# Weighing V for eight heads in one run on TensorE, a ring of six transposed copies, and two mLSTM tiles in shared room (8 cores)

## The chip, the cores and the metric

The kernel runs on one Trainium2 chip, on all 8 of its cores. Each core gets the same program and its own order of the eight batch elements; nothing is exchanged between cores. The metric is the device time of the slowest core in microseconds (us). Engines are named as in the profile: PE is TensorE's products, PEld its weight loads, DVE VectorE, ACT ScalarE, POOL GpSimd, SP the engine that issues the DMAs.

## The reference, cut to what matters

x is [8, 256, 128]. The decoder has two layers. Each of the three steps of a layer is computed from a layer norm and added to x.

```python
x = x + rnn(layernorm(x))                     # gated linear recurrence, 256 channels
x = x + cross_attention(layernorm(x), ctx)    # 16 heads of 8, bias -log(distance) * |scale|
x = x + moe(layernorm(x))                     # 8 experts, top 2, capacity over all 8 x 256 tokens
x = x + linear_attention(layernorm(x))        # gated, 16 heads of 8, scanned over time
x = x + mlstm(layernorm(x), ctx)              # 4 heads of 32
x = x + moe_gelu(layernorm(x))                # 8 experts, top 2, with biases

# cross attention
scores = einsum('bhqd,bhkd->bhqk', q, k) - log(dist + 1e-9) * |scale|
out    = einsum('bhqk,bhkd->bhqd', softmax(scores), v) @ Wo.T + bo
# mlstm: ig, fg are [B, 4, S]; cums = cumulative sum of log_sigmoid(fg)
log_D = cums[t] - cums[s] + ig[s]  (s <= t);  D = exp(log_D - max log_D)
```

The capacity of an expert depends on the choices of all tokens ahead, so each core computes the first layer's recurrence, attention and routing for all eight batch elements, and everything behind that for its own element alone.

## The kernel before, in words

**Slots.** The eight elements are eight slots k; slot 0 is the core's own. A slot of the attention has 16 units: two tiles of 128 queries by eight pairs of heads. For one unit and its two heads PE forms scores (`scores`, L1037, bf16 from `qr`, `kr` in bank 3 or 4), DVE adds the bias and takes the minimum (L1572, into `mix` and `mneg`), ACT forms the exponentials `prob` (L787), PE turns four 128 x 128 pieces (`turn_probs`, L1056, bank 5 or 6), and ACT or, for units 0 and 1 of a slot, DVE copies them to `pT` (L774, L1555). `weigh` (L1078) then multiplies them by V from `v_pad` into bank 7 (VALUE). Each of its products has 32 columns of weights at one of four groups of columns (`tile_position`), and 128 tokens stream through it. After the last unit of a slot ACT copies bank 7 to `value` (L803), PE spreads it by heads (L1111), and DVE divides by the sums.

**Runs of weighing.** Before the change one call of `weigh` takes a quad: two units, four heads, and both tiles of 128 keys. The program has 8 products for it; the trace records each FP32 product with its weight load twice, so a run of `weigh` shows as x16 there. In the trace `weigh` is x1024 in all, 64 runs.

```python
for kt in range(NT):
    for h in range(4 * t, 4 * t + 4):
        ...
        last = nc.tensor.matmul(bank[VALUE][g * GROUP:(g + 1) * GROUP, to:to + P], window,
                                pT[:, unit % PT_RING, tok(NT * j + kt)], start=first, stop=kt == NT - 1,
                                tile_position=(0, g * GROUP), skip_group_check=True)
last.then_inc(pv_done.sem, 1)
```

**The order.** Every engine's program is a set of lanes (opening, `rnn`, `proj`, `attention`, `outcome`, `own_route`, `first_moe`), written as generators that yield a position counted in slots; `together` always takes the lane with the least position. Round u of the attention lane on PE is: scores of unit u + 2, `weigh` if one is due, transposes of unit u - 2. A quad is due when (u - 4) % 2 is 1, for the units u - 5 and u - 4. The other lanes put projections of the next slots (L916, L924, L938, L942, L1020, L1021), the recurrence's output (L933) and the first five experts (L1160, L1141) between rounds.

**What a step waits for.** Scores wait for the bias of two units before (`s_biased`); transposes for `p_ready` and for the copy of two units before (`pT_act`, `pT_dve`); `weigh` for the copies of its units, and the first of a slot for `v_ready` and `value_ready`. A copy waits for `p_turned`, and from the ring's length on for the run that reads the place it writes (`pv_done`). ACT's copy of `value` waits for the slot's last run.

**The recurrence in a slot.** ACT forms three gates (L711), DVE the candidate (L1413), the input (L1508) and two scans over time (L1513); PE then forms the output (L933), and the layer norm for the attention of two slots on comes behind it.

**Keys and queries.** POOL and DVE cut them in three bf16 parts; they go to DRAM and back into `kr`, `qr` on SP's queue (L483, L486, L494).

**The mLSTM's rows.** After the attention and the MoE of the first layer, `middle` runs the linear attention and the mLSTM. Its tile `u36` [36, 256] holds two sets of rows that PE turns (L1288), `umax_t` [128, 256] the running maximum that PE spreads (L1291). POOL clears both in the opening (`set_buffers`, L579, L580), together with four clears ahead of them and `chosen` behind.

**Tiles that are done early.** `attn` [128, 2, 16, 8] and `attnT` [128, 256] are written and read in slot 0's outcome alone, up to `attn_y`.

Of the kernel before, what the change touches and what calls it, by code (L numbers as in the profile page):

```python
# [21 lines left out]
P = 128  # L22
# [17 lines left out]
QUADS = UNITS // 2  # L40
HID_RING = 3

SC_RING, PROB_RING, PT_RING, V_RING = 4, 4, 5, 3
# [73 lines left out]
def decoder(nc, a, out):  # L117
    with ExitStack() as ctx:
# [3 lines left out]
        def sig(name, per):  # L122
            return Signal(nc, ctx, name, per)
# [24 lines left out]
        umax_t = sb("umax_t", [P, S])  # L148
# [112 lines left out]
        ig, fsum, fmin, fabs, fln, fcum, _, _ = (rows[:, i] for i in range(8))  # L261
        umax = umax_t[0:MH, :]
        u36 = sb("u36", [36, S])
# [32 lines left out]
        values_centred = ctx.enter_context(nc.semaphore("values_centred"))  # L296
        counting_set = ctx.enter_context(nc.semaphore("counting_set"))
# [42 lines left out]
        pv_done = sig("pv_done", QUADS)  # L340
# [115 lines left out]
        CONSTS, BUFFERS, PREPARED, LATER_OPS = 4, 7, 4, 8  # L456
# [110 lines left out]
        def _(pool):  # L567
# [5 lines left out]
            def set_buffers():  # L573
# [5 lines left out]
                nc.gpsimd.memset(u36[:], 0.0).then_inc(buffers_set, 1)  # L579
                nc.gpsimd.memset(umax_t[:], 0.0).then_inc(buffers_set, 1)  # L580
# [82 lines left out]
            def middle():  # L663
                yield 0.0
                inverse_root(3, 0)
                yield 0.14
# [29 lines left out]
        def _(act):  # L696
# [72 lines left out]
            def attention():  # L769
                def turned_copy(unit):  # L770
                    act.wait_ge(p_turned.sem, unit + 1)
                    if unit >= PT_RING:
                        act.wait_ge(pv_done.sem, (unit - PT_RING) // 2 + 1)
# [24 lines left out]
            def outcome(k):  # L798
                yield out_at(k, 0.02)
                act.wait_ge(pv_done.sem, pv_done.at(k, QUADS))  # L800
# [99 lines left out]
        def _(pe):  # L900
# [122 lines left out]
            def attention():  # L1023
# [35 lines left out]
                def weigh(quad):  # L1059

                    k, q = divmod(quad, QUADS)
                    qt, t = divmod(q, H // 4)
# [5 lines left out]
                    wait_copied(2 * quad)  # L1068
                    wait_copied(2 * quad + 1)
                    for kt in range(NT):  # L1070
                        for h in range(4 * t, 4 * t + 4):
                            r, g, m = SPOT[h]
                            unit, j = 2 * quad + (h % 4) // 2, h % 2
# [12 lines left out]
                for unit in range(ALL_UNITS + WEIGH_LAG):  # L1086
# [4 lines left out]
                    if WEIGH_LAG < unit and (unit - WEIGH_LAG) % 2 == 1:  # L1091
                        weigh((unit - WEIGH_LAG) // 2)
# [116 lines left out]
            def middle():  # L1209
# [73 lines left out]
                pe.wait_ge(buffers_set, BUFFERS)  # L1283
# [67 lines left out]
        def _(dve):  # L1351
# [166 lines left out]
            def proj(k):  # L1518
# [7 lines left out]
                if k >= V_RING:  # L1526
                    dve.wait_ge(pv_done.sem, pv_done.at(k - V_RING, QUADS))
# [22 lines left out]
            def attention():  # L1550
                def turned_copy(unit):
                    dve.wait_ge(p_turned.sem, unit + 1)
                    if unit >= PT_RING:
                        dve.wait_ge(pv_done.sem, (unit - PT_RING) // 2 + 1)
# [169 lines left out]
            def middle():  # L1724
# [53 lines left out]
                link(nc.vector.tensor_tensor_scan(fcum, fmin, fln, 0.0, ALU.add, ALU.subtract))  # L1778
# [178 lines left out]
```

## Time and profile before

| | us |
|---|---|
| three runs | 345.19, 346.3, 346.8 |
| median | 346.3 |
| profiled execution, its own time | 348.29 |
| its span (slowest core) | 346.6 |
| PE, DVE, ACT, POOL busy in it | 311.4, 233.9, 244.4, 69.6 |

The span runs from the first to the last instruction of the slowest core, core 4. A group's busy time counts overlapping instructions once, so PE's busy time has the drain of each product in it, as far as the profile models it.

### The profile page before, as it was taken

The page shows a single profiled execution, that of the slowest core. Times are in us where ns is not written, and L with a number is a line of the kernel's source. Part 1 is how long each engine was busy: PE and PEld are TensorE (multiplying, and loading weights), DVE is VectorE, ACT ScalarE, POOL GpSimd, SP SyncE. Part 2 cuts the span into 40 slices and gives each one's busy share as a digit, 9 for nine tenths or more (in the row PEclk, how much of TensorE's full clock was granted, in tenths as well). Part 3 has the DMA queues.
Part 4 walks back from the last instruction along what each step waited for, and adds up shares of the span by engine and source line. Part 5 has one row for each costly group of instructions (what it writes and reads, how often), then busy time and mean ns, then how long its engine had stood idle before and what let it go on. Part 6 is the DMA issues. An engine that isn't in the chain of part 4 may idle for free.

```text
span 346.6 us, 8399 instructions; the slowest of 8 cores (341.2 to 346.6 us)
## 1 busy us (share of the span) xinstructions
PE 311.4 (90%) x2821; PEld 250.9 (72%) x2821; DVE 233.9 (68%) x973; ACT 244.4 (71%) x560; POOL 69.6 (20%) x95
## 2 busy tenths in 40 slices
PE   2884986799999999999999999999998898988996
PEld 1673764577677777787787787778876686777996
DVE  3463675638998987989996988776672685554212
ACT  1774485779999989989989988998893250405451
POOL 5141141214224114115026014000000040130000
PEclk9998798879999999999999999999999999999999
DMA  6456116953923813912502602684040000000000
GB/s 188 150 175 151 26 39 140 208 178 73 223 59 113 209 33 84 223 48 61 139 3 61 140 2 62 144 237 124 2 122 3 0 0 0 2 0 2 2 2 15
DMA packets 26679, 29.83 MB, mean 86 GB/s; under 512 B 2876, under 2 KB 21700, under 8 KB 25428
## 3 DMA queue, kind: packets, MB, share of 16 engines
q1 hardware_dynamic: 26636, 29.29, 33.4%
q8 instruction: 23, 0.38, 0.5%
q14 instruction: 20, 0.16, 0.2%
HBM read 24.95 MB, written 4.33 MB: 84 GB/s over the span
## 4 chain that ended last, share of the span: by engine, by line
PE 60%; DVE 12%; DMA 9%; issue 8%; ACT 7%; SPq 2%; POOL 1%; DVEq 0%; POOLq 0%; ACTq 0%
PE bank L1056 12%; PE bank L1141 8%; PE bank L1078 7%; PE bank L1037 5%; PE bank L924 5%; PE bank L1327 4%; ACT prob L787 4%; DMA kr<-bounce_k 3%; PE bank L1160 3%; DMA bounce_k<-qk_p 2%; PE bank L911 2%; DVE mix L1572 2%; PE bank L916 2%; PE bank L933 2%; DVE mix L1413 1%
## 5 line engine op out<-in xcount | busy, mean ns | idle before, releaser
L787 ACT ACTIVATE prob<-mix,mneg 128x256 f32<-128x256 f32 x256 | 120.4, 510 | 15.2 <-DVE mneg L1572 15.1
L1572 DVE CUSTOM_DVE_ANT_0 mix<-bank,nb 128x256 f32<-128x256 f32 x256 | 97.2, 418 | 25.5 <-PE bank L1037 20.8
L1056 PE MATMUL bank<-rnn_pack,prob 128*128 128x128 f32 x512 | 82.6, 285 | 0.1
L774 ACT COPY pT<-bank 128x512 f32<-128x512 f32 x112 | 65.0, 580 | 9.9 <-PE bank L1056 9.4
L1056 PEld LDWEIGHTS bank<-rnn_pack,prob 128*128 128x128 f32 x512 | 58.8, 144 | 15.3 <-issue 12.4
L1037 PE MATMUL bank<-kr,qr 72*128 72x256 bf16 x256 | 50.6, 280 | 3.4 <-DMA kr<-bounce_k 2.5
L1078 PE MATMUL bank<-pT,v_pad 128*32 128x128 f32 x1024 | 42.1, 283 | 3.1 <-ACT pT L774 2.9
L1078 PEld LDWEIGHTS bank<-pT,v_pad 128*32 128x32 f32 x1024 | 24.7, 110 | 19.0 <-issue 11.4
L1037 PEld LDWEIGHTS bank<-kr,qr 72*128 72x128 bf16 x256 | 24.9, 101 | 10.6 <-DMA kr<-bounce_k 2.8
L1141 PE MATMUL bank<-w_down,hid 128*128 128x128 f32 x256 | 31.2, 276 | 0.0
L911 PE MATMUL bank<-idle_zeros 128*128 128x256 f32 x120 | 29.9, 398 | 1.0 <-ACT y_exp L834 1.0
L1141 PEld LDWEIGHTS bank<-w_down,hid 128*128 128x128 f32 x256 | 30.2, 192 | 0.5
L924 PE MATMUL bank<-n_rnn_xnT,rnn_pack 128*128 128x256 f32 x96 | 29.4, 418 | 1.1 <-ACT n_rnn_xnT L703 1.1
L911 PEld LDWEIGHTS bank<-idle_zeros 128*128 128x128 f32 x120 | 22.8, 197 | 4.6 <-ACT y_exp L834 1.1
L711 ACT ACTIVATE mix<-bank,b_rnn_half 128x256 f32<-128x256 f32 x48 | 20.8, 474 | 5.2 <-PE bank L924 5.1
L893 ACT ACTIVATE hid<-bank,later_pack 128x256 f32<-128x256 f32 x32 | 13.1, 476 | 11.9 <-PE bank L1327 11.7
L1572 DVE DVE_READ_ACCUMULATOR2_ANT mneg<- 128x1 f32 x256 | 21.2, 83 | 0.0
L924 PEld LDWEIGHTS bank<-n_rnn_xnT,rnn_pack 128*128 128x128 f32 x96 | 17.6, 211 | 3.4 <-ACT n_rnn_xnT L703 1.7
L631 POOL TENSOR_TENSOR mix<-mix,qk_p 128x512 f32<-128x512 f32 x7 | 8.1, 1163 | 54.9 <-DVE qk_p L1545 54.9
L933 PE MATMUL bank<-wd_rnn,mix 128*128 128x128 f32 x64 | 10.0, 304 | 10.0 <-DVE mix L1513 9.7
L1850 DVE SCALAR_TENSOR_TENSOR x_e<-bank,gate,x_e 128x128 f32<-128x128 f32 x16 | 4.9, 347 | 20.2 <-PE bank L1141 20.2
L703 ACT COPY n_rnn_xnT<-bank 128x256 f32<-128x256 f32 x10 | 3.8, 378 | 18.9 <-PE bank L916 18.9
(269 smaller groups left out, 451.1 us busy)
## 6 DMA issues: line engine op xcount, KB each, us to landing
kr<-bounce_k SPq DMA_DIRECT2D x24, 192.0 KB
w_up<-in_w_up SPq DMA_DIRECT2D x8, 512.0 KB, 8.6
w_down<-in_w_down SPq DMA_DIRECT2D x8, 512.0 KB, 10.6
qr<-bounce_q SPq DMA_DIRECT2D x21, 192.0 KB
nb<-in_dist SPq DMA_DIRECT2D x8, 256.0 KB, 5.5
bounce_k<-qk_p SPq DMA_DIRECT2D x8, 192.0 KB, 2.5
bounce_q<-qk_p SPq DMA_DIRECT2D x7, 192.0 KB, 2.1
later_pack<-in_later_pack SPq DMA_DIRECT2D x1, 1028.5 KB
```

The costliest lines, as they stand in the source:

```text
L711: ins = nc.scalar.activation(dst[:, e], gate_bank(k, g)[:, e * S:(e + 1) * S], ACT.Tanh, bias=b_rnn_half[:, g * EH + e:g * EH + e + 1], sc ...
L774: nc.scalar.copy(pT[:, unit % PT_RING], bank[TURN + unit % 2][:]).then_inc(pT_act.sem, 1)
L787: last = nc.scalar.activation(prob[:, unit % PROB_RING, j], sc[:, unit % SC_RING, j], ACT.Exp, scale=-1.0, bias=mneg[:, k % 2, col:col + 1])
L911: nc.tensor.matmul(bank[idle][:, 0:S], idle_zeros[:, 0:P], idle_zeros[:], start=True, stop=True)
L924: ins = nc.tensor.matmul(gate_bank(k, g)[:, half(e)], w_rnn[:, c * P:(c + 1) * P], n_rnn.xnT[:], start=True, stop=True)
L933: last = nc.tensor.matmul(bank[RNN][:, tok(n)], hT[:, e, tok(n)], wd_rnn[:, e], start=(e == 0), stop=(e == EH - 1))
L1037: last = nc.tensor.matmul(bank[SCORE + unit % 2][:, half(j)], qr[:, k % 2, h, tok(qt)], kr[:, k % 2, h, :], start=True, stop=True)
L1056: last = nc.tensor.transpose(bank[TURN + unit % 2][:, tok(NT * j + kt)], prob[:, unit % PROB_RING, j, tok(kt)], ident[:])
L1078: last = nc.tensor.matmul(bank[VALUE][g * GROUP:(g + 1) * GROUP, to:to + P], window, pT[:, unit % PT_RING, tok(NT * j + kt)], start=first, ...
L1141: last = nc.tensor.matmul(to[:, tok(n)], hid[:, e % HID_RING, c, tok(n)], w_down[:, e, c], start=(c == 0), stop=(c == FC - 1))
L1327: last = nc.tensor.matmul(bank[2 * (e % 2) + c2][:, half(c)], w_up[:, e, f:f + P], n_moe.xnT[:], start=True, stop=True)
L1572: last = nc.vector.tensor_tensor_reduce(sc[:, unit % SC_RING, j], bank[SCORE + unit % 2][:, j * S:(j + 1) * S], nb[:, k, qt], 1.0, BIG, AL ...
```

## The change

`weigh` now takes an octet: four units, eight heads. It is due in round u when (u - 4) % 4 is 3. Its four waits for copies come ahead of its first product. `pv_done` is counted in octets wherever it is waited for. The ring `pT` has six places in place of five. `umax_t` and `u36` have no room of their own any more: they are views of `attnT` and of the first 36 partitions of `attn`. POOL clears them in `middle`, behind the inverse root of the third norm and a wait for `attn_y`; PE waits for both clears in place of `buffers_set`, and DVE waits for them ahead of its first write of `u36`.

```diff
-QUADS = UNITS // 2
+OCTETS = UNITS // 4
-SC_RING, PROB_RING, PT_RING, V_RING = 4, 4, 5, 3
+SC_RING, PROB_RING, PT_RING, V_RING = 4, 4, 6, 3
...
-        umax_t = sb("umax_t", [P, S])
+        umax_t = attnT
         umax = umax_t[0:MH, :]
-        u36 = sb("u36", [36, S])
+        u36 = attn[0:36].rearrange("p n h d -> p (n h d)")
...
-                nc.gpsimd.memset(u36[:], 0.0).then_inc(buffers_set, 1)
-                nc.gpsimd.memset(umax_t[:], 0.0).then_inc(buffers_set, 1)
...
             def middle():
                 yield 0.0
                 inverse_root(3, 0)
+                pool.wait_ge(attn_y.sem, 1)
+                nc.gpsimd.memset(u36[:], 0.0).then_inc(rows_cleared, 1)
+                nc.gpsimd.memset(umax_t[:], 0.0).then_inc(rows_cleared, 1)
...
                     if unit >= PT_RING:
-                        act.wait_ge(pv_done.sem, (unit - PT_RING) // 2 + 1)
+                        act.wait_ge(pv_done.sem, (unit - PT_RING) // 4 + 1)
...
-                def weigh(quad):
-                    k, q = divmod(quad, QUADS)
-                    qt, t = divmod(q, H // 4)
+                def weigh(octet):
+                    k, q = divmod(octet, OCTETS)
+                    qt, t = divmod(q, H // 8)
...
-                    wait_copied(2 * quad)
-                    wait_copied(2 * quad + 1)
+                    for n in range(4):
+                        wait_copied(4 * octet + n)
                     for kt in range(NT):
-                        for h in range(4 * t, 4 * t + 4):
+                        for h in range(8 * t, 8 * t + 8):
                             r, g, m = SPOT[h]
-                            unit, j = 2 * quad + (h % 4) // 2, h % 2
+                            unit, j = 4 * octet + (h % 8) // 2, h % 2
...
-                    if WEIGH_LAG < unit and (unit - WEIGH_LAG) % 2 == 1:
-                        weigh((unit - WEIGH_LAG) // 2)
+                    if WEIGH_LAG < unit and (unit - WEIGH_LAG) % 4 == 3:
+                        weigh((unit - WEIGH_LAG) // 4)
...
-                pe.wait_ge(buffers_set, BUFFERS)
+                pe.wait_ge(rows_cleared, 2)
...
+                dve.wait_ge(rows_cleared, 2)
                 link(nc.vector.tensor_tensor(u36[0:MH, :], ig, fcum, ALU.subtract))
```

PE in slot 1, behind the output of slot 3's recurrence (rounds 9 to 11), before. A row is the line, the operation, the tile written and the tiles read, and its size; L1078 is `weigh`, L1056 the transposes, L1037 the scores.

```order
L1078 MATMUL bank<-pT,v_pad 32x128 [waits pT_act]
L1078 MATMUL bank<-pT,v_pad 32x128 x7
L1056 MATMUL bank<-rnn_pack,prob 128x128 [waits pT_act,p_ready]
L1056 MATMUL bank<-rnn_pack,prob 128x128 x3
L1037 MATMUL bank<-kr,qr 128x256 [waits s_biased]
L1037 MATMUL bank<-kr,qr 128x256
L1056 MATMUL bank<-rnn_pack,prob 128x128 [waits pT_act,p_ready]
L1056 MATMUL bank<-rnn_pack,prob 128x128 x3
L1037 MATMUL bank<-kr,qr 128x256 [waits s_biased]
L1037 MATMUL bank<-kr,qr 128x256
L1078 MATMUL bank<-pT,v_pad 32x128 [waits pT_act]
L1078 MATMUL bank<-pT,v_pad 32x128 x7
```

The same place after the change, where lines are two higher (L1080 is `weigh`):

```order
L1058 MATMUL bank<-rnn_pack,prob 128x128 [waits pT_act,p_ready]
L1058 MATMUL bank<-rnn_pack,prob 128x128 x3
L1039 MATMUL bank<-kr,qr 128x256 [waits s_biased]
L1039 MATMUL bank<-kr,qr 128x256
L1058 MATMUL bank<-rnn_pack,prob 128x128 [waits pT_act,p_ready]
L1058 MATMUL bank<-rnn_pack,prob 128x128 x3
L1039 MATMUL bank<-kr,qr 128x256 [waits s_biased]
L1039 MATMUL bank<-kr,qr 128x256
L1080 MATMUL bank<-pT,v_pad 32x128 [waits pT_act]
L1080 MATMUL bank<-pT,v_pad 32x128 x15
```

The run of round 9 is gone, and the run of round 11 has twice its products.

PE at the start of slot 1, its first run of weighing (round 5), before:

```order
L1037 MATMUL bank<-kr,qr 128x256 [waits s_biased]
L1037 MATMUL bank<-kr,qr 128x256
L924 MATMUL bank<-n_rnn_xnT,rnn_pack 128x256
L1078 MATMUL bank<-pT,v_pad 32x128 [waits pT_dve,value_ready,v_ready]
L1078 MATMUL bank<-pT,v_pad 32x128 x7
L1056 MATMUL bank<-rnn_pack,prob 128x128 [waits pT_dve,p_ready]
L1056 MATMUL bank<-rnn_pack,prob 128x128 x3
```

and the first run of slot 1 after the change (round 7), with the transposes behind it:

```order
L1039 MATMUL bank<-kr,qr 128x256 [waits s_biased]
L1039 MATMUL bank<-kr,qr 128x256
L1080 MATMUL bank<-pT,v_pad 32x128 [waits pT_dve,pT_act,value_ready,v_ready]
L1080 MATMUL bank<-pT,v_pad 32x128 x15
L1058 MATMUL bank<-rnn_pack,prob 128x128 [waits pT_act,p_ready]
L1058 MATMUL bank<-rnn_pack,prob 128x128 x3
```

The first run of a slot, which waits for `value_ready` and `v_ready`, now comes two rounds later, and it waits for copies of both engines. The order of DVE and of ACT is the same as before; on POOL only the two clears move.

## Rows read from the trace of the kernel before

**Rows 1.** The page's first line: span, and spans of the cores.

```profile
span 346.6 us, 8399 instructions; the slowest of 8 cores (341.2 to 346.6 us)
```

**Rows 2.** The page, part 4: shares of the chain that ended last, by engine.

```profile
PE 60%; DVE 12%; DMA 9%; issue 8%; ACT 7%; SPq 2%; POOL 1%; DVEq 0%; POOLq 0%; ACTq 0%
```

**Rows 3.** Windows: busy time per engine, granted clock, DMA share and GB/s, core 4.

```profile
core 4: us, PE busy (x) PEld busy (x) DVE busy (x) ACT busy (x) POOL busy (x), PEclk, DMA share, GB/s
67.00:73.70 6.70, 6.40 (x39) 5.06 (x40) 2.33 (x12) 3.43 (x8) 0.00 (x0) 0.50 1.05 336
133.30:141.60 8.30, 8.07 (x83) 6.32 (x83) 7.26 (x25) 8.28 (x20) 1.95 (x4) 1.00 0.69 157
142.70:160.80 18.10, 18.07 (x203) 14.24 (x202) 16.90 (x83) 16.44 (x40) 3.96 (x5) 1.00 0.33 83
222.00:264.00 42.00, 40.43 (x468) 32.52 (x469) 26.06 (x115) 36.19 (x82) 0.43 (x2) 1.00 0.43 118
```

**Rows 4.** The chain, 133 to 142 us: start, us, what.

```profile
133.32 0.03 ACT value L803
...
140.74 0.68 DVE mix L1513
...
141.55 1.13 PE bank L933 x8
```

**Rows 5.** PE's timeline at a run of weighing: start, us, engine, line, tiles.

```profile
156.69 0.38 PE L1037 MATMUL bank<-kr,qr 72*128 72x256 bf16 x2
157.00 0.64 PE L1078 MATMUL bank<-pT,v_pad 128*32 128x128 f32 x16
157.58 0.66 PE L1056 MATMUL bank<-rnn_pack,prob 128*128 128x128 f32 x4
158.07 0.38 PE L1037 MATMUL bank<-kr,qr 72*128 72x256 bf16 x2
```

**Rows 6.** PE's timeline with no run of weighing between.

```profile
137.59 0.38 PE L1037 MATMUL bank<-kr,qr 72*128 72x256 bf16 x2
137.82 0.60 PE L1056 MATMUL bank<-rnn_pack,prob 128*128 128x128 f32 x4
138.25 0.38 PE L1037 MATMUL bank<-kr,qr 72*128 72x256 bf16 x2
```

**Rows 7.** Line 1078: durations in ns, minimum, median, maximum.

```profile
L1078 PE MATMUL bank<-pT,v_pad x1024: 269/273/423, 48.0 to 263.7; 128*32 128x128 f32 x171
```

**Rows 8.** PE's timeline where slot 1's keys arrive, and the chain's DMA piece.

```profile
67.30 0.61 PE L1037 MATMUL bank<-kr,qr 72*128 72x256 bf16 x2 [2.52 <-DMA kr<-bounce_k]
56.52 10.73 DMA kr<-bounce_k
```

**Rows 9.** The chain's runs of weighing behind 67.3 us, 43 in all: some of them.

```profile
70.04 1.01 PE bank L1078 x16
...
75.60 0.57 PE bank L1078 x16
...
213.49 0.65 PE bank L1078 x16
...
263.33 0.64 PE bank L1078 x16
```

**Rows 10.** Waits between 80 and 240 us: us in total, times, longest.

```profile
ACT pT L774 <- PE bank L1056: 3.3, 7, 0.6
ACT value L803 <- PE bank L1078: 1.7, 5, 0.4
```

**Rows 11.** POOL's timeline: opening and middle.

```profile
3.66 0.30 POOL L580 MEMSET umax_t<- 128x256 f32 x1
...
4.18 0.70 POOL L585 TENSOR_TENSOR n_rnn_rstd<-n_rnn_ve,mhalf 128x2 f32<-128x2 f32 x1 [0.18 <-DVE n_rnn_ve L1380]
...
281.29 1.27 POOL L672 TENSOR_TENSOR mix<-mix 128x512 f32<-128x512 f32 x1 [6.48 <-ACT mix L857]
```

**Rows 12.** The chain in the opening: its first load.

```profile
1.25 4.62 DMA rnn_pack<-in_rnn_pack
```

More of the change, by code:

```diff
@@ L296, in decoder @@
         values_centred = ctx.enter_context(nc.semaphore("values_centred"))
+        rows_cleared = ctx.enter_context(nc.semaphore("rows_cleared"))
         counting_set = ctx.enter_context(nc.semaphore("counting_set"))
@@ L339, in decoder @@
         pT_act = sig("pT_act", len(ACT_COPIES))
-        pv_done = sig("pv_done", QUADS)
+        pv_done = sig("pv_done", OCTETS)
         value_ready = sig("value_ready", 1)
@@ L455, in decoder @@
         RNN_LOADS, ROW_LOADS, OUT_LOADS, LOADS, LATER_LOADS = 1, 1, 1, 1, 5
-        CONSTS, BUFFERS, PREPARED, LATER_OPS = 4, 7, 4, 8
+        CONSTS, BUFFERS, PREPARED, LATER_OPS = 4, 5, 4, 8
         def setup_load(eng, dst, src, arrived):
@@ L799, in outcome @@
                 yield out_at(k, 0.02)
-                act.wait_ge(pv_done.sem, pv_done.at(k, QUADS))
+                act.wait_ge(pv_done.sem, pv_done.at(k, OCTETS))
                 if k >= 1:
@@ L1526, in proj @@
                 if k >= V_RING:
-                    dve.wait_ge(pv_done.sem, pv_done.at(k - V_RING, QUADS))
+                    dve.wait_ge(pv_done.sem, pv_done.at(k - V_RING, OCTETS))
                 nc.vector.tensor_tensor(v_pad[:, k % V_RING, :, 1:, 0:HD], bank[PROJ][:, S:2 * S].rearrange("p (n h d) -> p n h d", n=NT, h=H),
@@ L1553, in turned_copy @@
                     if unit >= PT_RING:
-                        dve.wait_ge(pv_done.sem, (unit - PT_RING) // 2 + 1)
+                        dve.wait_ge(pv_done.sem, (unit - PT_RING) // 4 + 1)
                     nc.vector.tensor_copy(pT[:, unit % PT_RING], bank[TURN + unit % 2][:]).then_inc(pT_dve.sem, 1)
```

## The prediction

> **What bounds the kernel now.** I read the page's first line: it is of the slowest core, 346.6 us of span, and the quickest has 341.2 [rows 1]. The times shown are 345.19, 346.3 and 346.8 us; the profiled execution took 348.29 us, 1.7 over its span and 2.0 over the median. I work out a difference against the span and take it off the median, 346.3.
>
> The chain of waits says which engine to look at: TensorE holds 60% of it, ScalarE 7%, VectorE 12%, DMA 9% [rows 2]. An average over stages is not enough, so I cut the attention into stretches [rows 3]. In 142.7 to 160.8 us, between two outputs of the recurrence, PE is busy 18.07 of 18.10 us and ScalarE 16.44. So PE sets the pace there, and 1.66 us is all that ScalarE has in hand. From 133.3 to 141.6 it is the other way: ScalarE is busy 8.28 of 8.30 us. The chain there goes through the copy of `value`, the gates of the recurrence, and the scan (L1513), and comes back to PE at L933 [rows 4]. The same pair of stretches recurs in each of slots 1 to 5.
>
> **What a run of weighing costs.** In the PE timeline around 157 us, scores (L1037) start at 156.69, the weighing (L1078) at 157.00, the transposes (L1056) at 157.58, and the next scores at 158.07 [rows 5]: 1.38 us. Where no weighing lies between, scores and transposes go from 137.59 to 138.25, 0.66 us [rows 6]. The run thus costs 0.72 us. Its 16 products start in fours, one for each group of 32 columns. The four full-width transposes take 0.43 us, 0.11 each [rows 6], and a product of the run streams as many columns as one of them, so four rounds are 0.44 us of work. The other 0.28 us is paid once per run: 0.09 before it (0.31 from scores to weighing, against 0.22 to 0.23), some 0.14 between its first start and the transposes' start, 0.06 in the transposes behind it (0.49 against 0.43). Within the run there is no such gap: the row of 16 lasts 0.64 us, of which one product is 0.27 [rows 7], so the starts spread over 0.37 us for three steps, 0.12 each.
>
> **The change part by part.** (1) *Weighing.* 64 runs of 16 become 32 of 32; the products are the same 1024. PE works 32 x 0.28 = 9.0 us less. Two runs cost 1.44 us, and a new one 0.44 + 0.72 = 1.16. The order shows that of each pair the first run vanishes and its products stand ahead of the second's, in the same place of the program, with the same lag of four units behind the last copy.
>
> What of it lies on the path that sets the end? Up to 67.3 us nothing does: PE then waits 2.52 us for kr, whose DMA is the chain's piece of 10.73 us [rows 8]. Behind it I went through the chain and asked for each of the 30 pairs (the first of which has one run before the wait) whether its runs stand on it. Both do in 20 pairs, from the one at 75.60 us to the one that ends the attention at 263.33 [rows 9]; these give 20 x 0.28 = 5.6 us. In 7 pairs neither does: six in the stretches where the recurrence is the chain [rows 4], and one in ScalarE's copies and exponentials of slot 6. They give nothing. In 3 pairs the first is off the chain and the second on it, at 70.04 and 213.49 us [rows 9] and in the last but one; there 16 products that nothing waited for come onto the chain. That costs 0.44 us at each of the last two. At 70.04 us PE is at its lower clock level, 1.2 GHz (granted clock 0.50 from 67 to 73.7 us, [rows 3]; 16 products take 1.01 us there, where they take 0.57 at 75.60), so up to 0.44 x 2 = 0.9 us there. I take 0.7 and keep 0.4 and 0.9 for the range. Sum: -5.6 + 0.4 + 0.4 + 0.7 = -4.1 us.
>
> (2) *Longer runs.* A run of 32 holds back the transposes and the next scores by 0.44 us more than one of 16. ScalarE waited 3.3 us in 7 places for transposes and 1.7 us in 5 for the run ahead of `value`, between 80 and 240 us [rows 10]. While PE is the later one, such waits cost nothing, so I take 0. The scores of two units, four units of exponentials and now six copies are in hand, and the three units between runs are shorter by what the run is longer. If they do cost, the price is what ScalarE has left; see the second rival.
>
> (3) *Ring of six.* A copy into a slot of the ring waits for the run that reads it. Now copy 4o+6 waits for octet o. Its transposes stand behind that run on PE, so it is done before `p_turned` lets the copy go: 0, as before (no wait of a copy for L1078 is among the waits). No copy from either engine changes place.
>
> (4) *Shared room.* POOL's two clears of 0.30 us leave the opening [rows 11]. They stood ahead of the first inverse root at 4.18 us, which waits for VectorE in the trace, and the chain there is the load of rnn_pack, landing at 5.87 us [rows 12]: 0. They come back behind the root of the third norm, where POOL stands idle for 6.48 us ahead of its work at 281.29 us [rows 11]: 0, with 0.3 us as an upper bound if they slow VectorE's normalisation beside them. What waits for them, VectorE at its first write of `u36` and PE, comes behind that work. Nothing on SP's queue moves.
>
> Sum: -4.1 us, so **342.2 us** against 346.3 (and 344.2 against the profiled 348.29).
>
> The price of a switch can also be had from a page. The Trainium skill, TensorE: Matmul & The Clock Gate (Single matmul latency), gives an isolated product of N columns (398 + N) / 2.4 ns at the full clock. As an estimate, two ends exposed at 219 ns in place of the 0.11 us of the transposes' row are 0.22 us a run, and the sum would be 20 x 0.22 - 1.5 = 2.9 us, 343.4; no row here shows a product quite alone, and the 0.28 of the timeline decides.
>
> **The rivals.** *All of it counts.* The chain moves onto PE wherever it has slack, and all 29 vanished runs behind 67.3 us pay with no product exposed: 29 x 0.28 = 8.1 us, 338.2. For it: PE is busy 8.07 of 8.30 us even where it is not the chain. Against: ScalarE is full there, and the recurrence's steps stay as they are.
>
> *ScalarE becomes the bound.* Each of the three runs in an 18 us stretch holds ScalarE 0.44 us longer, 1.3 us of its 1.66; PE's freed 3 x 0.28 = 0.84 then shrinks to 0.36. For the 14 on-chain pairs before 214 us that is 1.7 in place of 3.9 us; the 6 later ones, with ScalarE at 36.2 of 42 us [rows 3], keep 1.7. Less the 1.5 above: 1.9 us, 344.4. For it: most of the 1.66 us are waits for PE or for what PE feeds. Against: the transposes come earlier by as much between the runs. The Trainium skill, TensorEngine Tiling (PSUM Bottleneck), says that tiles speed up TensorE but not the copies out of PSUM, which may then bound. Here the copies are beside the exponentials on ScalarE; by that page the gain stops at this rival, and so far the trace has PE later.
>
> *Nothing gained.* The second rival without the later six pairs, where the last copies would set the pace too: 1.7 us against the 1.5 exposed, 346.1.
>
> *Slower: starved behind each run.* After each of 30 octets ScalarE and VectorE stand until the transposes come, PE then waits for them in turn, and the 0.44 us are paid in full: 30 x (0.44 - 0.28) = +4.8 us, 351.1. It decides from 0.28 us exposed per run. For it: ScalarE already waits behind a run for `value`. Against: two pairs of scores are in hand at a run's start, and the new run is 1.16 us in all.
>
> *The change doesn't do what it says*, because something between the two halves splits the run: excluded, as all four copies are waited for ahead of its first product.
>
> **How the numbers follow.** Forecast 0.57, all of it 0.12, ScalarE 0.17, nothing gained 0.08, slower 0.06. A measurement of this kernel can tell 0.5%, 1.7 us, so faster means under 344.6. That holds for nearly all of the first two and a bit over half of the third: 0.54 + 0.12 + 0.10 = 0.76. Same: 0.03 + 0.07 + 0.08 = 0.18. Slower 0.06. The range goes down past the second case by 0.4 us, 337.8, and up over the third by 1.4, 345.8; it leaves out the last two. Those margins are for the bounds of the unknown costs (0.3 us for POOL, 0.4 to 0.9 at 70.04 us) and for the lower clock level from 67 to 73.7 us, at which 6.4 us of PE's work would take half; whether it falls there or later is not this change's to choose.
>
> **What would show it.** 32 runs of 32, lasting some 1.1 us from first start to the last end; the step from a run's first start to the transposes 0.58 + 0.44 = 1.02 us; slots of 26.3 to 26.7 us where they were 27.3 to 27.5; PE's share of busy time down by some 2 points and ScalarE's up by one. The stretch between outputs of the recurrence should shrink by 0.8 us from 18.1, that of the recurrence not at all. It is wrong if ScalarE's waits for L1056 grow by over 2 us, if gaps show inside runs, or if the slots stay at 27.3.

## The result, and the profile after

Twenty executions of the changed kernel on one chip, beside twenty of the kernel before: 345.65 us median (343.78 to 353.62) against 346.45 (345.19 to 348.66). The ratio is 0.9954, 95% interval 0.9932 to 0.9975: faster by some 1.6 us, where 4.1 were forecast. Five of the twenty executions of the changed kernel, none of the kernel before, are slow ones (349.40 to 353.62 us, with single cores that have a lower mean clock); they stand in the median and the span of values, but not in this ratio or in any later one. The time lies in the range, near its upper end. The profiled execution took 345.61 us, with 343.9 of span on core 0.

The page of the kernel after, its first line, busy times (part 1), and the chain by engine:

```profile
span 343.9 us, 8399 instructions; the slowest of 8 cores (339.3 to 343.9 us)
...
PE 304.7 (89%) x2821; PEld 253.9 (74%) x2821; DVE 232.4 (68%) x973; ACT 243.6 (71%) x560; POOL 69.6 (20%) x95
...
PE 64%; DVE 10%; DMA 9%; issue 7%; ACT 6%; SPq 2%; POOL 1%; DVEq 0%; POOLq 0%; ACTq 0%
```

PE is busy 6.7 us less in all, but it holds more of the chain, 64% where it held 60% [rows 2]. PE's timeline of the kernel after at a new run, to be held against [rows 5, 6]:

```profile
229.02 0.39 PE L1039 MATMUL bank<-kr,qr 72*128 72x256 bf16 x2
229.34 1.08 PE L1080 MATMUL bank<-pT,v_pad 128*32 128x128 f32 x32
230.35 0.66 PE L1058 MATMUL bank<-rnn_pack,prob 128*128 128x128 f32 x4
230.84 0.38 PE L1039 MATMUL bank<-kr,qr 72*128 72x256 bf16 x2
```

From scores to scores it takes 1.82 us, of which 0.66 are the step without a run: the run of 32 costs 1.16 us, as worked out, against 2 x 0.72 for two runs of 16. The start-to-start step to the transposes is 1.01 us. The price of a switch on TensorE, 0.28 us, holds. What does not hold is how much of it reaches the end.

**Slot by slot.** All later readings use one measure: the time from the first exponential of a slot to that of the next, for slot 7 to the start of the last product of its last run of weighing, as the median over the eight cores of one profiled execution. From slot 3 on the cores of one execution agree within 0.12 us, mostly within 0.05. In slot 2 single cores lie 0.2 to 0.4 us off, or 1.6 us and more where the clock falls. Slots 0 and 1 differ by up to 3 us between cores, as keys arrive and the clock falls. In us:

| kernel | slot 2 | 3 | 4 | 5 | 6 | 7 | 2 to 7 |
|---|---|---|---|---|---|---|---|
| before | 27.57 | 27.30 | 27.54 | 27.03 | 25.02 | 30.11 | 164.57 |
| after | 27.22 | 26.54 | 26.97 | 26.33 | 25.89 | 30.80 | 163.75 |
| e1 octets in slots 0 to 5, quads in 6, 7 | 27.22 | 26.54 | 26.97 | 26.33 | 25.91 | 30.11 | 163.08 |
| e5 quads in 0 to 5, octets in 6, 7 | 27.57 | 27.30 | 27.53 | 27.04 | 25.02 | 30.80 | 165.26 |
| e9 three octets, two quads; quads in 6, 7 | 27.21 | 26.64 | 26.63 | 26.36 | 25.46 | 30.11 | 162.41 |
| e12 three octets, two quads, in all slots | 27.21 | 26.64 | 26.63 | 26.36 | 25.44 | 30.85 | 163.13 |
| e18 two octets, four quads; quads in 6, 7 | 27.22 | 26.93 | 26.93 | 26.66 | 25.46 | 30.11 | 163.31 |
| e6 octets, more copies on VectorE in 6, 7 | 27.22 | 26.54 | 26.96 | 26.38 | 26.22 | 34.06 | 167.38 |
| e3 octets, each run behind the transposes | 28.54 | 26.91 | 27.40 | 26.65 | 25.56 | 30.15 | 165.21 |
| e13 quads, half the products | 28.72 | 25.77 | 26.65 | 25.50 | 24.58 | 28.59 | |
| e14 octets, half the products | 26.65 | 25.66 | 26.42 | 25.00 | 25.05 | 28.41 | |
| e17 as e13, half copies in 6, 7 | 30.04 | 25.77 | 26.66 | 25.50 | 22.92 | 27.67 | |
| e16 as e14, half copies in 6, 7 | 26.65 | 25.66 | 26.42 | 25.00 | 23.35 | 27.02 | |

So the change gains 2.38 us in slots 2 to 5, where 12 pairs at 0.28 promised 3.4, and gives back 0.87 + 0.69 in slots 6 and 7, where 0.8 more was to be gained. One correction belongs to slot 6. The octet of units 8 to 11 stands so late in its slot that the exponential of the next slot's first unit comes ahead of it. Slots 2 to 6 therefore begin 0.43 us early and give it back at their second unit (unit 97, slot 6's second, stands 0.43 us later beside unit 96 than with quads); slot 7 does not begin early (e5). So 0.43 of slot 6's 0.87 was lent by slot 1's end, ahead of the table, and is no loss: the gain in slots 2 to 7 is 0.82 + 0.43 = 1.25 us. The other 0.44 comes at the fifth exponential pair of slot 6 (unit 100), behind the octet that ends slot 5. In e9 and e18, where slot 5 ends in quads, it is not there.

**Where slots 2 to 5 fall short.** PE's timeline of the kernel before, core 4, ahead of a slot's last run and of `value`:

```profile
158.73 1.03 PE L924 MATMUL bank<-n_rnn_xnT,rnn_pack 128*128 128x256 f32 x4
159.75 0.39 PE L1037 MATMUL bank<-kr,qr 72*128 72x256 bf16 x2
160.07 0.65 PE L1078 MATMUL bank<-pT,v_pad 128*32 128x128 f32 x16
```

The same place of the kernel after, core 0:

```profile
155.36 1.13 PE L926 MATMUL bank<-n_rnn_xnT,rnn_pack 128*128 128x256 f32 x4
156.82 0.39 PE L1039 MATMUL bank<-kr,qr 72*128 72x256 bf16 x2 [0.33 <-DVE mneg L1574]
157.15 1.08 PE L1080 MATMUL bank<-pT,v_pad 128*32 128x128 f32 x32
```

TensorE arrives earlier, finds VectorE not done with `mneg`, and waits 0.33 us before it may form the scores. Then it does 32 products, 0.44 us more than before, while ScalarE stands. ScalarE's timeline, before:

```profile
160.78 0.59 ACT L803 COPY value<-bank 128x512 f32<-128x512 f32 x1 [0.18 <-PE bank L1078]
```

and after:

```profile
158.29 0.59 ACT L805 COPY value<-bank 128x512 f32<-128x512 f32 x1 [0.62 <-PE bank L1080]
```

Its wait for `value` went from 0.18 to 0.62 us. Between 78 and 237 us, about the stretch of [rows 10], the waits of the kernel after are:

```profile
ACT value L805 <- PE bank L1080: 3.0, 5, 0.9
...
ACT pT L776 <- PE bank L1058: 2.8, 5, 0.7
```

The second, the sign named in the prediction, did not grow (3.3 us before); the first did, from 1.7 to 3.0.

**Where slot 7 loses.** Slots 6 and 7 have no next slot to project, so less work stands between the rounds of TensorE. PE's timeline at the end of the attention, core 4, before:

```profile
255.35 0.66 PE L1056 MATMUL bank<-rnn_pack,prob 128*128 128x128 f32 x4
...
256.82 0.65 PE L1078 MATMUL bank<-pT,v_pad 128*32 128x128 f32 x16
...
259.34 0.64 PE L1078 MATMUL bank<-pT,v_pad 128*32 128x128 f32 x16 [0.65 <-ACT pT L774]
...
261.33 0.65 PE L1078 MATMUL bank<-pT,v_pad 128*32 128x128 f32 x16
...
263.33 0.64 PE L1078 MATMUL bank<-pT,v_pad 128*32 128x128 f32 x16 [0.77 <-ACT pT L774]
```

and after, core 0:

```profile
255.03 0.63 PE L1058 MATMUL bank<-rnn_pack,prob 128*128 128x128 f32 x4 [0.65 <-ACT pT L776]
256.31 1.08 PE L1080 MATMUL bank<-pT,v_pad 128*32 128x128 f32 x32 [0.65 <-ACT pT L776]
257.32 1.09 PE L1058 MATMUL bank<-rnn_pack,prob 128*128 128x128 f32 x8
258.74 0.63 PE L1058 MATMUL bank<-rnn_pack,prob 128*128 128x128 f32 x4 [0.33 <-ACT pT L776]
260.13 1.08 PE L1080 MATMUL bank<-pT,v_pad 128*32 128x128 f32 x32 [0.77 <-ACT pT L776]
```

Both kernels wait 0.77 us for ScalarE's last copy; behind it stood 16 products and now stand 32. Ahead of that TensorE now waits for copies in places where it did not. The page's groups (part 5) of the whole program say the same: busy us and mean ns, then the idle time ahead of them. Before:

```profile
L1056 PE MATMUL bank<-rnn_pack,prob 128*128 128x128 f32 x512 | 82.6, 285 | 0.1
...
L1078 PE MATMUL bank<-pT,v_pad 128*32 128x128 f32 x1024 | 42.1, 283 | 3.1 <-ACT pT L774 2.9
```

and after:

```profile
L1058 PE MATMUL bank<-rnn_pack,prob 128*128 128x128 f32 x512 | 80.3, 280 | 2.4 <-ACT pT L776 2.1
...
L1080 PE MATMUL bank<-pT,v_pad 128*32 128x128 f32 x1024 | 35.2, 278 | 4.6 <-ACT pT L776 4.3
```

Windows of the kernel after, core 0, as in [rows 3]: the recurrence's stretch, then the one between two outputs of it, up to the end of the slot's last run:

```profile
131.27:139.26 7.99, 7.86 (x83) 6.43 (x83) 7.12 (x25) 7.94 (x20) 2.08 (x4) 1.00 0.48 107
140.39:158.23 17.84, 17.47 (x203) 14.38 (x202) 16.78 (x85) 16.34 (x39) 4.30 (x5) 1.00 0.46 114
```

The first took 8.2 us before (133.32 to 141.55 [rows 4]) and takes 8.0; the second took 18.1 and takes 17.8, where 17.3 was forecast. TensorE is no longer busy throughout the second: it is idle for 0.37 us where it had 0.03.

### The profile page after: what moved, and what is told of

It is laid out like the page before. It is cut to its first block, busy times and chain, and to the rows that moved or that the text cites. A ratio compares the mean times of both kernels' runs of the same rounds, so it can differ in the third digit from the quotient of the medians.

```text
span 343.9 us, 8399 instructions; the slowest of 8 cores (339.3 to 343.9 us)
## 1 busy us (share of the span) xinstructions
PE 304.7 (89%) x2821; PEld 253.9 (74%) x2821; DVE 232.4 (68%) x973; ACT 243.6 (71%) x560; POOL 69.6 (20%) x95
## 4 chain that ended last, share of the span: by engine, by line
PE 64%; DVE 10%; DMA 9%; issue 7%; ACT 6%; SPq 2%; POOL 1%; DVEq 0%; POOLq 0%; ACTq 0%
PE bank L1058 12%; PE bank L1143 8%; PE bank L1080 8%; PE bank L1039 6%; PE bank L926 5%; PE bank L1329 4%; PE bank L1162 4%; DMA kr<-bounce_k 3%; DMA bounce_k<-qk_p 2%; ACT prob L789 2%; PE bank L913 2%; PE bank L1113 2%; PE bank L918 2%; DVE mix L1574 2%; ACT pT L776 2%
## 5 line engine op out<-in xcount | busy, mean ns | idle before, releaser
L1058 PE MATMUL bank<-rnn_pack,prob 128*128 128x128 f32 x512 | 80.3, 280 | 2.4 <-ACT pT L776 2.1
L1058 PEld LDWEIGHTS bank<-rnn_pack,prob 128*128 128x128 f32 x512 | 59.6, 143 | 13.2 <-issue 6.6
L1080 PE MATMUL bank<-pT,v_pad 128*32 128x128 f32 x1024 | 35.2, 278 | 4.6 <-ACT pT L776 4.3
L1080 PEld LDWEIGHTS bank<-pT,v_pad 128*32 128x32 f32 x1024 | 26.9, 111 | 13.2 <-ACT pT L776 6.6
L1039 PEld LDWEIGHTS bank<-kr,qr 72*128 72x128 bf16 x256 | 23.9, 100 | 14.1 <-DVE mneg L1574 3.9
L913 PE MATMUL bank<-idle_zeros 128*128 128x256 f32 x120 | 31.1, 412 | 1.0 <-ACT y_exp L836 1.0
L913 PEld LDWEIGHTS bank<-idle_zeros 128*128 128x128 f32 x120 | 24.2, 208 | 4.6 <-ACT y_exp L836 1.1
```

The lines of the kernel that those rows point to most:

```text
L913: nc.tensor.matmul(bank[idle][:, 0:S], idle_zeros[:, 0:P], idle_zeros[:], start=True, stop=True)
L1039: last = nc.tensor.matmul(bank[SCORE + unit % 2][:, half(j)], qr[:, k % 2, h, tok(qt)], kr[:, k % 2, h, :], start=True, stop=True)
L1058: last = nc.tensor.transpose(bank[TURN + unit % 2][:, tok(NT * j + kt)], prob[:, unit % PROB_RING, j, tok(kt)], ident[:])
```

## The experiments

In all kernels a table of run lengths takes the place of the fixed octet; e20 is the change written so. In short:

```diff
-OCTETS = UNITS // 4
+RUN_UNITS = [4] * 8          # units in a run, by slot; here as in the change
+RUNS = [(u, RUN_UNITS[k]) for k in range(SLOTS) for u in range(k * UNITS, (k + 1) * UNITS, RUN_UNITS[k])]
```

### One half of the slots each: e1 and e5

```diff
+RUN_UNITS = [4] * 6 + [2] * 2      (e1)
+RUN_UNITS = [2] * 6 + [4] * 2      (e5)
```

e1:

> Octets in slots 0 to 5, quads in slots 6 and 7; ring of six and shared room as in the change. Theory A (ScalarE paces slots 6 and 7, where PE has no next slot to project, and a long run is exposed there): slot 6 takes 25.0 and slot 7 30.1 us as before the change, slots 2 to 5 keep 26.3 to 27.2 us; ratio to before 0.991, 1.5 us under the changed kernel. Rival B (the loss in slots 6 and 7 is a shift that comes from earlier slots, not from the runs in them): slot 6 stays near 25.9, slot 7 near 30.8, ratio 0.995.

e5:

> Quads in slots 0 to 5, octets in 6 and 7: the other half of the change alone. Theory A: slots 2 to 5 as before (27.57, 27.30, 27.54, 27.03); slot 6, whose loss came from the octet that ends slot 5, stays near 25.0, and slot 7 takes the loss of the last octets, 30.8: 0.7 us slower than before in all. Rival C (octets in slots 6 and 7 cost by themselves): slot 6 25.9 and slot 7 30.8, 1.6 us slower.

e1 took 344.86 us median, ratio 0.9945 (0.9920 to 0.9969). Theory A is right for slot 7, rival B for slot 6: slot 7 falls back from 30.80 to 30.11, slot 6 stays at 25.91. In e5, of which there is one execution, it is the reverse: slot 7 has its 30.80, slot 6 is 25.02. So the octets in slot 7 cost 0.69 us, and slot 6's own octets neither earn nor cost: what slot 6 loses comes from the octets ahead of it, against rival C of e5. The two halves add up to the change within 0.02 us a slot.

### The last octet of a slot: e9 and e12

```diff
+RUN_UNITS = [[4, 4, 4, 2, 2]] * 6 + [[2] * 8] * 2      (e9)
+RUN_UNITS = [[4, 4, 4, 2, 2]] * 8                      (e12)
```

e9:

> Slots 0 to 5 have three octets and then two quads each, slots 6 and 7 quads alone. Theory A (the last octet of a slot delays ScalarE's copy of value by its longer products, and what ScalarE loses there is not made good): in slots 2 to 5 the wait for value falls back from 0.51 to 0.35 us, each slot pays one more switch (0.28 us) and gets back about 0.42, so each is 0.1 to 0.2 us shorter than in the changed kernel (27.22, 26.54, 26.97, 26.33); slot 6 falls from 25.89 to 25.0, slot 7 from 30.80 to 30.1. Together about 2 us under the changed kernel and 3 us under the kernel before: 343.3 us, ratio 0.991 to before. Rival B (every switch saved on TensorE pays, wherever it stands): slots 2 to 5 become 0.28 us longer than in the changed kernel (27.5, 26.8, 27.2, 26.6), and the whole is level with the changed kernel or slower.

e12:

> Three octets and two quads in all eight slots. Theory A (only the last octet of a slot costs; in slots 6 and 7 the others are worth nothing and cost nothing): slots 6 and 7 as with quads alone, 25.0 and 30.1 us, and the whole equal to the kernel with quads in slots 6 and 7 within 0.3 us. Rival C (any octet in slots 6 and 7 starves ScalarE, since no projections stand between the rounds): slot 6 25.5 to 25.9, slot 7 30.5 to 30.8, the whole 0.9 to 1.5 us slower than with quads there.

With one more switch in each of slots 2 to 5 (4 x 0.28 us of TensorE's time), e9 is 0.22 us shorter there than the change, and slot 6 gets 0.43 back. So the octet ahead of `value` is worth nothing or less. Of theory A that holds, but its 0.1 to 0.2 us in every slot shows in slot 4 alone (0.34), where TensorE had waited for `mneg`. In e12 slot 7 has 30.85 us though it ends in quads: there A is wrong and C right, the earlier octets cost as much. Slot 6 is as in e9, so there C is wrong. In time e9 gave a ratio of 0.9977 (0.9951 to 1.0004) and e12 0.9972 (0.9937 to 1.0006), less than the slots promise; in the profiled execution of e9 the stretch behind the attention took the difference back (last section).

### Which octets earn: e18, with e19 and e20 beside it

```diff
+RUN_UNITS = [[2, 2, 4, 4, 2, 2]] * 6 + [[2] * 8] * 2   (e18)
```

> In slots 0 to 5 only the two octets whose switches the chain of the kernel before paid for (units 4 to 7 and 8 to 11) are left, the rest are quads; slots 6 and 7 have quads alone. Theory A (in a slot of 27 us exactly these two earn 0.28 us each, the octet in the stretch of the recurrence earns nothing and the one ahead of value gives its gain back): slots 2 to 5 level with three octets and two quads (27.21, 26.64, 26.63, 26.36) within 0.1 us each. Rival (the octet in the recurrence stretch earns as well): each of these slots 0.2 to 0.3 us longer. Rival (its longer run delays the recurrence's products): each shorter.

e19 is e9 again, e20 the change again, on the same chip:

> The kernel with three octets and two quads in slots 0 to 5 and quads in 6 and 7 once more, on the same chip as the changed kernel: from the slots it should be 1.3 us under the changed kernel and 2.2 us under the kernel before (344.2 us where before has 346.4), if the stretch at the lower clock behind the attention falls alike in all three; since that stretch varies by 1.65 us from core to core, the time may not show it.

> The changed kernel's order once more, with its runs kept in a table: slots as in the changed kernel within 0.05 us, the time 0.8 to 1.6 us under the kernel before. It stands beside the others as the level that a better version has to beat.

The rival is right in three of four slots: without the octet in the recurrence's stretch slots 3, 4 and 5 are 0.29, 0.30 and 0.30 us longer, slot 2 is the same. Adding up slots 2 to 5 (109.44 us before):

| | us | step | per octet |
|---|---|---|---|
| two octets a slot (units 4 to 11), e18 | 107.74 | -1.70 | -0.21 |
| with units 0 to 3, e9 | 106.84 | -0.90 | -0.23 |
| with units 12 to 15, the change | 107.06 | +0.22 | +0.05 |

The times: e18 345.77 us, ratio 0.9971 (0.9943 to 0.9999); e19 344.59, 0.9929 (0.9903 to 0.9955); e20 346.00, 0.9968 (0.9934 to 1.0002), with 346.94 before. e19 is the lowest of this chip, but e9 was not on its own, and the intervals overlap: that three octets and two quads beat the change is shown in the slots, not in the time.

### What TensorE's time is worth: e13, e14, e17, e16

The weighing leaves out the second tile of 128 keys in all slots; e17 and e16 also copy only the half that is used, on ScalarE in slots 6 and 7. There is one execution of each, and what is read is the length of the slots.

```diff
-                    for kt in range(NT):
+                    for kt in range(1):
...
+                    if unit >= 6 * UNITS:      (e17, e16)
+                        dst, src = (x.rearrange("p (j k t) -> p j k t", j=2, k=NT)[:, :, 0] for x in (dst, src))
```

e13, quads:

> Quads in all slots, and the weighing leaves out its second tile of 128 keys: each run has half its products, 0.22 us less work for TensorE, the runs and switches stay 64. It prices TensorE's time slot by slot. Theory A (TensorE paces slots 2 to 5 but not 6 and 7, where ScalarE is as late): slots 2 to 5 get 1.3 us shorter than before for the six runs on the chain (26.3, 26.0, 26.2, 25.7), slots 6 and 7 by at most 0.5 (24.5, 29.6). Rival B (TensorE paces slots 6 and 7 as well, and octets are slow there for another reason): slot 6 loses 8 x 0.22 = 1.7 us (23.3) and slot 7 as much (28.4).

e14, octets:

> As the one before, with octets: a run has 0.44 us of work and one switch, so it is as long as a quad's run in the kernel before. Theory L (an octet loses in slots 6 and 7 because its run is long and holds back transposes): with runs this short nothing is lost, slots 6 and 7 are level with the half quads within 0.2 us or 0.3 to 1.1 us shorter, and slots 2 to 5 are 0.8 us shorter than the half quads. Rival P (an octet loses because of its place: half of its work comes later, onto the chain ahead of value and at the end): still 0.2 us longer than the half quads in slot 6 and in slot 7, since 0.22 us of products are delayed to where nothing else is in hand.

e17, quads, half copies:

> Quads with half the products, and in slots 6 and 7 ScalarE copies only the half of each transposed tile that is used, 0.2 to 0.3 us less for each of 28 copies, 3 to 4 us a slot. Theory A (ScalarE holds slots 6 and 7): both slots get 1 to 2 us shorter than with whole copies, until TensorE paces them. Rival B (TensorE paces them): within 0.2 us of the half quads with whole copies.

e16, octets, half copies:

> As the one before, with octets. Theory A: once ScalarE has room in slots 6 and 7, TensorE paces them and a switch saved pays there as well: slots 6 and 7 each 0.8 to 1.1 us shorter than with quads (four switches of 0.28 us). Rival B: TensorE always paced them and octets still lose: slots 6 and 7 level with the quads or up to 0.7 us longer.

e13 takes 8 x 0.22 = 1.76 us of work off TensorE in each slot. Slots 3, 4 and 5 give 1.53, 0.89 and 1.53 us of it, 75% on average. The octets' share is about that, 0.21 to 0.23 of 0.28, but neither is even from slot to slot: the octet beside the recurrence gives 0.3 in slots 3 to 5 and nothing in slot 2. Slot 6 gives 0.44, a quarter; slot 7 gives 1.52. Lighter copies take 1.66 us off slot 6 and 0.92 off slot 7 (e17 beside e13). So ScalarE holds slot 6, and both engines by turns slot 7; A and B were each right in one slot.

Octets beside quads in slot 7: +0.69 us with whole products (e5), -0.18 with half (e14 beside e13), -0.65 with light copies as well (e16 beside e17). That agrees with theory L, for slot 7: a run of 32 is too long for what ScalarE has in hand there, a run of 16 is not, and with room on ScalarE more than half of the 4 x 0.28 us is earned. Slot 6 is longer with octets in these forms too, by 0.47 (e14) and 0.43 (e16). Some 0.24 of it is the early start again, smaller with half the products. Then 0.22 comes at unit 100, behind slot 5's last octet, half of the 0.44 that it was with whole products. That is rival P's price: the products of the vanished run, moved behind the later one, are paid in full. Slot 6's own octets are worth nothing in any form, from unit 101 on the exponentials stand as with quads. With lighter copies (e16) I expected a gain there. In e17 PE is busy 22.43 us of the slot's 22.92, in e16 21.75 of 23.34: the time that the octets free becomes idle time. Which wait takes it I did not find. Theory L also forecast 0.8 us a slot from octets in slots 2 to 5. Slots 3, 4 and 5 give 0.11, 0.23 and 0.50: with less work on TensorE a switch saved is worth less.

### Moving copies to VectorE: e6

```diff
-    return unit % UNITS in ACT_COPIES
+    return unit % UNITS in (ACT_COPIES if unit < 6 * UNITS else (2, 3, 4, 6, 7, 8, 10, 11, 12, 14, 15))
```

> Octets as in the changed kernel; in slots 6 and 7 VectorE makes five of the 16 copies (units 0, 1, 5, 9, 13) in place of two, which takes three copies of 0.58 us, 1.7 us a slot, off ScalarE and adds three of 0.69 us to VectorE. Theory A (in slots 6 and 7 ScalarE is as late as TensorE, so that a switch saved on TensorE gives nothing): both slots get shorter, slot 6 from 25.9 towards 25.0 and slot 7 from 30.8 towards 29.8, 1 to 2 us in all. Rival B (TensorE still sets the pace there and the octets themselves are slow): both slots stay within 0.2 us.

349.81 us, ratio 1.0104 (1.0044 to 1.0164); beside the change slot 7 became 3.3 us longer and slot 6 0.3. The waits of e6 from 230 to 264 us, core 0:

```profile
DVE pT L1560 <- PE bank L1060: 6.7, 4, 2.7
ACT prob L791 <- DVE mneg L1577: 5.0, 3, 2.2
```

VectorE stands in its program before a copy, 6.7 us in 4 places, while the minima that ScalarE's exponentials need are queued behind it. The run tells nothing for or against either theory; it made a third engine late. e17 took its place.

### The other parts: e2, e4 and e3

Quads in all slots with the ring of six and the shared room kept (e2); octets with a ring of five (e4); the change with each run behind its round's transposes instead of ahead (e3).

```diff
+RUN_UNITS = [2] * 8                                   (e2)
+SC_RING, PROB_RING, PT_RING, V_RING = 4, 4, 5, 3      (e4)
...
                     yield unit_at(unit + 0.38)
+                    if TURN_LAG <= unit < ALL_UNITS + TURN_LAG:
+                        turn_probs(unit - TURN_LAG)
                     if WEIGH_LAG <= unit and ...:
                         weigh(RUN_OF[unit - WEIGH_LAG])
```

> The change with its runs of weighing undone: quads in all slots, ring of six, shared room and the late clears kept. Both theories: the ring and the room are worth nothing, ratio to before 1.000 within 0.002, all slots as before (27.6, 27.3, 27.5, 27.0, 25.0, 30.1 us for slots 2 to 7). If ring or room cost something, it shows here: over 1.002 means that octets alone are worth more than the changed kernel shows.

> The change with a ring of five copies in place of six, all else kept. Now copy 4o+5 overwrites copy 4o; its transposes stand directly behind octet o on PE. Both theories: no copy waits, same slots as the changed kernel within 0.05 us, ratio 0.995. If the ring of six was needed for octets: copies wait for pv_done, slots longer by 0.1 us or more.

> Octets in all slots, but in each round the transposes stand ahead of the run of weighing, not behind it. Theory A (ScalarE waits for transposes held back by the run): ScalarE has its next copy to do while the run lasts; slots 6 and 7 lose most of their +0.9 and +0.7 us, ScalarE's waits for the transposes shrink by over half, ratio 0.988 to 0.992. Rival B (the time is lost elsewhere): slots 6 and 7 unchanged, ratio 0.995; or worse than 1.000 if the exponential of the turned unit is what PE then waits for.

e2: 346.43 us, ratio 0.9999 (0.9979 to 1.0020), every slot from 2 on within 0.02 us of before: the shared room costs nothing. e4: 345.84 us, 0.9956 (0.9925 to 0.9987), the slots of the change within 0.05 us: the sixth place earns nothing. e3: 348.74 us, 1.0045 (1.0019 to 1.0071), not the 0.988 to 0.992 of theory A. Slots 2 to 5 take 109.50 us, and in sum the gain of the octets is gone there: slot 2 is 0.97 us longer than before, slots 3 to 5 keep 0.91 of their 2.03. Which wait it is that grows there I did not follow up. But in slot 7 theory A is right: it takes 30.15 us, as with quads, though its last run still has 32 products behind ScalarE's last copy. So the 0.69 us come from transposes that stand behind a long run, as e14 says by another way. Slot 6 gets back 0.33 of its 0.87. Where a run stands in its round weighs as much as how many switches there are.

## Why the prediction was off, step by step

- *A run's price*: right. 1.16 us and 0.28 per switch are in the timeline, the runs last 1.0 to 1.1 us from first start to last end. The busy times of the weighing and the transposes fell by 9.2 us together (82.6 + 42.1 to 80.3 + 35.2), where 9.0 were worked out. What within a switch takes the 0.28 us no run here separates. The stated sign on PE's share of busy time came out smaller, 1.2 points where 2 were named; ScalarE's rose by 0.3. Of the slots only 3 and 5 came to the 26.3 to 26.7 us that were named.
- *"Both do in 20 pairs ... these give 20 x 0.28"*: this step failed, in two ways, the first in slots 2 to 5, the second in 6 and 7. In slots 2 to 5 it counted the pairs by whether their runs stood on the chain, at full price for one and nothing for another. Measured: the eight octets in the stretch where PE led gave 1.70 us (2.24 forecast), the four beside the recurrence 0.90 (nothing forecast), the four ahead of `value` lost 0.22 (1.12 forecast). The forecast of 3.4 against 2.4 hides two errors that partly cancel. A chain is one path; ScalarE was busy 16.44 of 18.10 us beside it [rows 3], VectorE 16.90, and where TensorE got ahead it stood for them (0.33 us for `mneg` above); by e13 three quarters of what is taken off TensorE reach the end of slots 3 to 5.
- *The same step in slots 6 and 7*: six on-chain pairs, -1.7 us. Measured: slot 6's octets 0, slot 7's +0.69. The waits of 0.65 and 0.77 us for ScalarE's copies, shown above in the timeline of the kernel before, were there to see; nearly all of TensorE's idle time ahead of L1078, 2.9 of 3.1 us on the page, was put down to them. That a longer run holds back the transposes there, and that this is what costs, e14 and e3 show.
- *Off/on pairs*: right in kind and size. The one at 213.49 us costs 0.45 (e1 beside e9 in slot 6), the last one is part of slot 7's 0.69. The 0.7 us at 70.04 us can't be read: slots 0 and 1 together came out shorter in all octet kernels, in the change by 1.1 us, but by 1.0 us also in e2 and e5, which have quads there.
- *(2) Longer runs: 0*: wrong. It was the right mechanism under the wrong rival. ScalarE's wait for `value` rose from 1.7 to 3.0 us in 80 to 240 us, and in slot 7 the length of the run ahead of the transposes is what costs (e14, e3).
- *(3), (4)*: right, 0 each (e4, e2).
- *The rivals*: the second, ScalarE as the bound at 344.4 us, is nearest in mechanism and size. It expected the whole of its loss in slots 1 to 5, and it came mostly in 6 and 7.
- *The page*: by the Trainium skill, TensorE: Matmul & The Clock Gate (Single matmul latency), I estimated 0.22 us a run, 343.4 us. The three earning octets paid 0.21 to 0.23 at the end on average, but not for that reason: TensorE's own time for a switch is 0.28 in the timeline, and e13 shows the rest as slack. By the Trainium skill, TensorEngine Tiling (Array Packing), PSUM Bottleneck, the copies out of PSUM may become the bottleneck once tiling has sped up TensorE. Slots 6 and 7 of this trace agree in kind, though the copies here are of full-width transposes: there are waits of 0.65 and 0.77 us of TensorE for them, and e17 takes 1.66 us off slot 6 by lighter copies alone.

**From slots to the time.** From slot 0's start to the last run the change takes 1.9 us off (medians: 0.8 and 0.3 in slots 0 and 1, 0.8 in 2 to 7). What the octets are shown to give is the 1.25 us of slots 2 to 7; how much of the 1.1 us in slots 0 and 1 is theirs stays open, as e2 and e5 are as much shorter there with quads. Over the 15 executions that the ratio uses, and 34 of the kernel before, the mean span of a core is 343.1 us before and 340.85 after, 2.25 less; that of the slowest core is 344.8 before and 343.5 after, 1.3 less. The metric is the slowest of eight, and the cores lie wider apart after the change. The last section shows one thing that sets them apart.

## What to carry to other kernels

Where one engine leads by a tenth, price the work taken out of it by what the next engine has in hand, stretch by stretch, and not by whether the chain runs through it: here three quarters of it reached the end in the full slots 3 to 5 and a quarter in one of the thin ones. Merging two runs moves half of the work behind the later one's wait, so leave the short runs where a single result is waited for (`value`) or where the engine behind has no work in hand (slot 7, where short runs at the end alone did not help, e12). When the slowest of several cores counts, compare the spans of all cores as well; a gain in the mean can be lost in their spread.

## What the runs showed of the hardware

What follows the attention comes in steps. From the last product of weighing to the end a core took about 82.9, 84.6 or 86.2 us with the same instructions, in the kernels before and after alike. The granted clock tells the cores apart. The kernel after, core 4 (82.9 us), then core 5 (86.2 us), windows of 5 us:

```profile
300.00:305.00 5.00, 5.00 (x19) 4.15 (x19) 2.42 (x11) 0.00 (x0) 2.30 (x2) 0.75 0.00 0
305.00:310.00 5.00, 4.29 (x22) 3.34 (x21) 2.94 (x14) 2.33 (x5) 0.15 (x1) 1.00 0.00 0
310.00:315.00 5.00, 4.50 (x31) 3.80 (x30) 1.63 (x6) 2.56 (x8) 0.00 (x0) 1.00 0.01 3
```

```profile
300.00:305.00 5.00, 4.27 (x19) 3.10 (x17) 2.52 (x11) 0.00 (x0) 2.20 (x2) 1.00 0.00 0
305.00:310.00 5.00, 3.60 (x12) 2.92 (x13) 2.50 (x12) 1.84 (x3) 0.24 (x1) 0.67 0.00 0
310.00:315.00 5.00, 4.51 (x14) 3.32 (x12) 1.08 (x5) 3.22 (x9) 0.00 (x0) 0.64 0.00 0
```

Both fall to 1.2 GHz once, core 4 for some 3.4 us from 299 us on, core 5 for some 6.8 us from 307 us on. The traces of all cores of the 13 kernels that leave no product out, 104 in all, fall in four groups. 14 cores have no fall there and take 82.9 to 83.1 us. 34 have one of 3.4 us that starts 41 to 42 us behind the last product of weighing, and take the same. 35 have one of 3.4 us that starts some 50 to 51 us behind it, and take 84.5 to 84.8 us. 21 have one of 6.8 us that starts 49.3 to 49.7 us behind it, and take 86.1 to 86.4 us. So the later fall costs half of its length, and the earlier one nothing. In the profiled execution of e9 six of eight cores had 84.5 us or more and in that of e19 seven, in the change three and in e20 two; in the mean over the cores that is 84.8 and 85.2 against 83.7 and 83.5 us, and it took back what the slots of e9 had gained on the change. Octets are not what it takes: e2 and e5, with quads in slots 0 to 5, have seven of eight cores at 84.5 us or more, and the kernel before five. What sets where the fall comes, these runs don't settle.

Less work went with more time in one place. In e13, with half the products, slot 2 took 26.3 us on three cores and 28.7 to 30.0 on five; on core 0 the granted clock was 0.50 from 90 to 100 us, on core 3 it was full. In e17, with the same products and runs there, it was again five cores. With octets in the same place (e14) six of eight cores had 26.65 us. Single cores of kernels with all products have a fall there too, of 3.4 us, and slot 2 is 1.6 us longer for it (two cores in e18, one in e12).
